# Cross-attention and FFN block: LN2 transposed by DMA from natural layout, codes in eight transfers, new orders

## The chip, the cores and the metric

One core of a Trainium2 chip (trn2) runs the whole kernel in one launch. The metric is device time of that core in microseconds (us). TensorE is PE, VectorE DVE, ScalarE ACT, GpSimd POOL, SyncE SP.

## The reference

x is 8 sequences of 128 rows by 256, ctx 8 by 128 by 128. Cut to what matters, with 16 heads of 128:

```
h = layernorm(x)                                  # LN1
q = rmsnorm(h @ Wq, gq);  k = rmsnorm(ctx @ Wk, gk);  v = ctx @ Wv
x = x + softmax(q k^T / sqrt(128)) v @ Wo
h = layernorm(x)                                  # LN2: over the 256 columns of each row
Wg, Wu, Wd = dequant_nvfp4(packed codes, scales)  # 4-bit codes, a scale per 32, 2048 hidden
x = x + (gelu(h @ Wg^T) * (h @ Wu^T)) @ Wd^T
```

## The kernel before

Every float32 operand of a product is kept as two float16 parts, high and low, and each product is three matmuls (hi hi, lo hi, hi lo) in `three`, lines 1181 to 1183. PE needs operands with the contracted axis on the partitions, so normalised rows are transposed.

**Stages.** The prelude (to about 54 us) loads weights, splits them (ACT the high, DVE or POOL the low part), and builds m = Wv Wo per head (`m_product`). The attention is 32 steps t: batch t // 4, four heads each, in a software pipeline. Step t has a key projection, a query projection, the sums of squares of both (roots by POOL, L417 and L422), scores, exponentials, normalised weights (POOL, L406), their transpose (PE, L1229), the mix with ctx (`mix`) and the output projection. From step 6 on keys are normalised and split in natural layout (L822, L581, L828) and transposed by a DMA of SP (`turn_keys`, L355) into `k_ring`. The FFN is 32 tiles u: `gates_and_ups(u)` (12 matmuls of 512 columns), GELU, product and split by ACT and DVE, `downs(u)` (12 of 256 columns). The first half of batches is needed at u = 0, the second at u = 4 (`first_tile(1)`), then the order alternates.

**LN2.** When a batch b has its four output projections, DVE adds them to x (`add_attention`, L884) and takes moments (L889, L894, L898), POOL the root (L427) and the normalised tile `xn2` in float32 (L433), PE transposes it in two matmuls (`ln2_turn`, L1218) into a PSUM bank of the scores, ACT writes the high part of the transposed tile (`ln2_high`, L605), and DVE the low part (`ln2_low`, L904).

**FFN codes and scales.** All codes are one DMA of 3072 KB (L350) ahead of the first key transpose on SP's queue; scales come in 64 small ones (L362). DVE unpacks codes per chunk (`copy_codes`, L913, then masks and joins), and POOL multiplies by scales (`weights`, L450). For chunks 0 and 1 that is cut into pieces spread over the attention slots (`PIECE_SLOT`), the rest is done in the FFN.

**Order.** Each engine runs its instructions in program order and waits on semaphores. The order is written out by hand for the first slots, and as a loop body over slots s (LEAD = 9 to LAST) for the rest, in which an index like s + 2 says which step a call serves.

## Time and profile before

| | us |
|---|---|
| three runs, median | 337.43 |
| three runs, lowest and highest | 336.38, 337.68 |
| the profiled execution | 336.42 |
| span in that profile | 334.6 |
| PE busy in the span | 315.0 |
| DVE, ACT, POOL busy | 259.0, 224.9, 230.6 |

The span runs from the first to the last instruction; 1.8 us of the profiled execution lie around it. Engines are pipelined, so that busy times of neighbours overlap a little, and a PE that counts as busy need not work at its peak. "Idle before" is charged to what released the engine last.

### The profile page before, as it was taken

The page shows a single profiled execution, that of the slowest core. Times are in us where ns is not written, and L with a number is a line of the kernel's source. Part 1 is how long each engine was busy: PE and PEld are TensorE (multiplying, and loading weights), DVE is VectorE, ACT ScalarE, POOL GpSimd, SP SyncE. Part 2 cuts the span into 40 slices and gives each one's busy share as a digit, 9 for nine tenths or more (in the row PEclk, how much of TensorE's full clock was granted, in tenths as well). Part 3 has the DMA queues.
Part 4 walks back from the last instruction along what each step waited for, and adds up shares of the span by engine and source line. Part 5 has one row for each costly group of instructions (what it writes and reads, how often), then busy time and mean ns, then how long its engine had stood idle before and what let it go on. Part 6 is the DMA issues. An engine that isn't in the chain of part 4 may idle for free.

```text
span 334.6 us, 8211 instructions
## 1 busy us (share of the span) xinstructions
PE 315.0 (94%) x2972; PEld 229.5 (69%) x2972; DVE 259.0 (77%) x542; ACT 224.9 (67%) x557; POOL 230.6 (69%) x227
## 2 busy tenths in 40 slices
PE   1789997999999999999999999999999999999995
PEld 0578785778878877887878866566655556665554
DVE  3899996998998979989999878773578457733443
ACT  3879996989999989999999975142333234323221
POOL 2598996989789999998999997685045807550000
PEclk9999999999999999999999999999999999999999
DMA  7991199154343342534333300000000000000011
GB/s 221 293 405 42 23 335 164 25 104 66 69 76 82 65 102 42 81 65 81 64 81 65 65 2 0 3 1 0 2 0 2 0 0 2 0 2 0 0 65 63
DMA packets 38534, 23.06 MB, mean 69 GB/s; under 512 B 31328, under 2 KB 35552, under 8 KB 38240
## 3 DMA queue, kind: packets, MB, share of 16 engines
q1 hardware_dynamic: 37936, 22.29, 27.5%
q8 instruction: 24, 0.39, 0.5%
q10 hardware_dynamic: 560, 0.26, 0.3%
q14 instruction: 14, 0.11, 0.1%
HBM read 14.16 MB, written 1.05 MB: 45 GB/s over the span
## 4 chain that ended last, share of the span: by engine, by line
PE 59%; DVE 14%; DMA 8%; POOL 7%; issue 6%; ACT 3%; SPq 2%; DVEq 0%; POOLq 0%; ACTq 0%
PE bank L1181 19%; PE bank L1183 19%; PE bank L1182 18%; DMA stage<-packed 3%; DMA stage<-wv_t 3%; PE bank L1229 2%; POOL k_rstd L417 2%; DVE kss L864 2%; POOL pn L406 2%; SPq L315 1%; DVE ffn L822 1%; POOL q_sq_lo L413 1%; DVE q_ring L856 1%; ACT prob L569 1%; DMA x_sb<-x 1%
## 5 line engine op out<-in xcount | busy, mean ns | idle before, releaser
L569 ACT ACTIVATE prob<-bank,neg_top,q_rstd 128x128 f32<-128x128 f32 x128 | 57.2, 476 | 2.6 <-DVE neg_top L839 2.6
L450 POOL TENSOR_TENSOR ffn<-stage,sc_hi 128x512 f16<-128x512 f16 (+1 forms) x30 | 32.2, 1090 | 37.4 <-DVE stage L928 37.4
L621 ACT ACTIVATE prob<-bank 128x512 f32<-128x512 f32 x32 | 19.1, 597 | 52.4 <-PE bank L1183 52.4
L950 DVE SCALAR_TENSOR_TENSOR bank<-bank,prob 128x512 f32<-128x512 f32 x32 | 22.3, 698 | 35.3 <-ACT prob L621 35.3
L1181 PE MATMUL bank<-xt_hi,wq_hi 128*128 128x128 f16 x256 | 45.3, 221 | 3.7 <-DVE q_ring L856 3.0
L1181 PE MATMUL bank<-xt_hi,ffn 128*128 128x512 f16 x128 | 48.5, 379 | 0.0
L1182 PE MATMUL bank<-xt_lo,ffn 128*128 128x512 f16 x128 | 48.5, 379 | 0.0
L1183 PE MATMUL bank<-xt_hi,ffn 128*128 128x512 f16 x128 | 48.5, 379 | 0.0
L1182 PE MATMUL bank<-xt_lo,wq_hi 128*128 128x128 f16 x256 | 45.3, 221 | 0.0
L1183 PE MATMUL bank<-xt_hi,wq_lo 128*128 128x128 f16 x256 | 45.2, 221 | 0.0
L417 POOL TENSOR_TENSOR k_rstd<-kss,mhalf 128x4 f32<-128x4 f32 x32 | 34.0, 1062 | 12.2 <-DVE kss L864 12.0
L422 POOL TENSOR_TENSOR q_rstd<-qms,mhalf 128x4 f32<-128x4 f32 x32 | 39.2, 1226 | 1.4 <-DVE qms L879 1.3
L632 ACT ACTIVATE pt_ring<-bank 128x512 f16<-128x512 f32 x32 | 19.1, 597 | 29.2 <-DVE bank L950 26.7
L1181 PE MATMUL bank<-ffn,pt_ring 128*128 128x256 f16 x128 | 34.9, 273 | 0.2 <-DVE pt_ring L956 0.2
L1181 PE MATMUL bank<-m_hi,u_ring 128*128 128x256 f16 x128 | 34.9, 273 | 0.1
L1183 PE MATMUL bank<-m_hi,u_ring 128*128 128x256 f16 x128 | 34.9, 273 | 0.0
L1182 PE MATMUL bank<-m_lo,u_ring 128*128 128x256 f16 x128 | 34.9, 273 | 0.0
L1182 PE MATMUL bank<-ffn,pt_ring 128*128 128x256 f16 x128 | 34.9, 273 | 0.0
L1183 PE MATMUL bank<-ffn,pt_ring 128*128 128x256 f16 x128 | 34.9, 273 | 0.0
L406 POOL TENSOR_TENSOR pn<-prob,rden 128x512 f32<-128x512 f32 x32 | 33.1, 1036 | 2.2 <-DVE rden L845 2.2
L413 POOL TENSOR_TENSOR q_sq_lo<-q_sq 128x512 f16<-128x512 f32 x32 | 33.8, 1057 | 0.9 <-ACT q_sq L600 0.9
L956 DVE TENSOR_TENSOR pt_ring<-bank,pt_ring 128x512 f16<-128x512 f32 x32 | 22.1, 689 | 13.0 <-ACT pt_ring L632 12.9
(115 smaller groups left out, 987.0 us busy)
## 6 DMA issues: line engine op xcount, KB each, us to landing
stage<-packed SPq DMA_DIRECT2D x1, 3072.0 KB, 11.3
stage<-scales SPq DMA_DIRECT2D x64, 48.0 KB, 2.2
stage<-wq SPq DMA_DIRECT2D x4, 512.0 KB, 5.6
stage<-wo SPq DMA_DIRECT2D x2, 1024.0 KB, 11.2
stage<-wk SPq DMA_DIRECT2D x4, 256.0 KB, 4.3
stage<-wv_t SPq DMA_DIRECT2D x1, 1024.0 KB, 10.9
out<-x_sb SPq DMA_DIRECT2D x8, 128.0 KB, 1.8
x_sb<-x SPq DMA_DIRECT2D x1, 768.0 KB, 7.2
```

What stands on the lines that cost most here:

```text
L406: nc.gpsimd.tensor_tensor(heads(pn[:, t % 2, :]), heads(prob[:, t % 2, :]), rden[:, t % 4, :].unsqueeze(2).broadcast_to([P, HG, T]), ALU.m ...
L413: nc.gpsimd.tensor_tensor(q_sq_lo[:, :], q_sq[:, :], q_sq_hi, ALU.subtract).then_inc(q_sq_split, 1)
L417: nc.gpsimd.tensor_tensor(k_rstd[:, t % 4, :], kss[:, t % 4, :], mhalf[:, 0:HG], ALU.pow).then_inc(k_rstd_done, 1)
L422: nc.gpsimd.tensor_tensor(q_rstd[:, t % 4, :], qms[:, t % 4, :], mhalf[:, 0:HG], ALU.pow).then_inc(q_rstd_done, 1)
L450: ins = nc.gpsimd.tensor_tensor(dst[:, :, k], mags[:, :, k], sc[:, k].unsqueeze(1).broadcast_to([P, 2, b - a]), ALU.mult)
L569: ins = nc.scalar.activation(prob[:, t % 2, h], S_BANK[t % 2][:, h], ACT.Exp, scale=q_rstd[:, t % 4, i:i + 1], bias=neg_top[:, t % 4, i:i ...
L621: nc.scalar.activation(prob[:, u % 2, :], bank[GATE[u % 2]][:, :], ACT.Gelu_apprx_tanh, scale=1.0 / (S_F * S_X)).then_inc(gelued, 1)
L950: nc.vector.scalar_tensor_tensor(out=up[:, :], in0=up[:, :], scalar=S_I / (S_F * S_X), in1=prob[:, u % 2, :], op0=ALU.mult, op1=ALU.mult). ...
L956: nc.vector.tensor_tensor(pt_ring[:, u % 2, 1, :], bank[UP[u % 2]][:, :], pt_ring[:, u % 2, 0, :], ALU.subtract).then_inc(h_lo, 1)
L1181: nc.tensor.matmul(dst, a_hi, b_hi, start=first, stop=False)
L1182: nc.tensor.matmul(dst, a_hi, b_lo, start=False, stop=False)
L1183: return nc.tensor.matmul(dst, a_lo, b_hi, start=False, stop=last)
```

## The change

LN2's normalised tile is scaled by 2^8 through the variance, split into float16 high and low parts in natural layout (`xn2_parts`), and one DMA transpose per batch (`turn_ln2`) writes both parts into `xt`, in which xt_hi and xt_lo now lie side by side. PE's `ln2_turn` is gone. The codes come in eight transfers of 384 KB, the first after the weights, the others between key transposes; chunk c is waited for by `copy_codes(c)`. The loads of the prelude and the orders on all engines are new; in the loop the output projection of a step stands one slot later, POOL's key roots stand further ahead, and POOL's weight pieces stand two steps later.

```
-        xt_hi = sb("xt_hi", [P, KD, B * T], F16)
-        xt_lo = sb("xt_lo", [P, KD, B * T], F16)
+        xt = sb("xt", [P, 2, KD, B * T], F16)
+        xt_hi, xt_lo = xt[:, 0, :, :], xt[:, 1, :, :]
+        xn2_parts = sb("xn2_parts", [P, 2, KD, P], F16)
-        def ln2_view(b):
-            return turn_view(NG * b + 10)
+        def ln2_view():
+            return xn2[:, :].rearrange("p (f two) -> p two f", two=2)
...
             load_ct(0, 2)
             load_wk(0)
+            load_wk(2)
             load_wk(1)
             load_wq(0)
-            load_wk(2)
+            load_wq(1)
+            load_wk(3)
             turn_ctx(0, 0, 2)
-            load_wk(3)
-            load_wq(1)
             turn_ctx(1, 0, 2)
             load_wq(2)
-            load_x()
+            load_ct(2, B)
             load_wo(0)
             load_wv()
             load_wq(3)
-            load_ct(2, B)
+            turn_ctx(0, 2, B)
+            load_x()
             load_wo(1)
-            turn_ctx(0, 2, B)
             turn_ctx(1, 2, B)
...
-            sp.dma_start(codes, packed).then_inc(codes_in, 16)
+            def load_codes(c):
+                cols = slice(CW * c, CW * c + CW)
+                sp.dma_start(codes[:, cols], packed[:, cols]).then_inc(codes_in[c], 16)
+
+            load_codes(0)
...
+            def turn_ln2(b):
+                sp.wait_ge(ln2_lo, b + 1)
+                sp.dma_start_transpose(
+                    xt[:, :, :, T * b:T * b + T].rearrange("p w k t -> p (w k) t"),
+                    xn2_parts[:, :, :, :].rearrange("p w k f -> p (w k f)")).then_inc(ln2_landed, 16)
...
             for t in range(DMA_KEYS, NS):
                 turn_keys(t)
+                if t % 2 == 0 and (t - DMA_KEYS) // 2 + 1 < CH:
+                    load_codes((t - DMA_KEYS) // 2 + 1)
                 if t % 3 == 0 and t // 3 - 2 < CH:
                     load_scales(t // 3 - 2)
+                if t % NG == 1 and t >= 13:
+                    turn_ln2((t - 13) // NG)
+            for b in range((NS - 14) // NG + 1, B):
+                turn_ln2(b)
...
             def ln2_norm_tile(b):
                 pool.wait_ge(ln2_rstd, b + 1)
-                need(pool, ln2_turned, b)
+                need(pool, ln2_lo, b)
...
             for s in range(LEAD, LAST):            # POOL's loop body
-                if batch_end(s - 7):
-                    ln2_norm_tile((s - 7) // NG)
-                if valid(s + 2):
-                    key_root(s + 2)
-                if valid(s):
-                    query_root(s)
-                if batch_end(s - 6):
-                    ln2_root((s - 6) // NG)
-                if valid(s + 1):
-                    square_low(s + 1)
-                if valid(s - 1):
-                    normalise_weights(s - 1)
-                for c, n, h in pieces_at(s - 1):
-                    weights(c, n, P * h, P * h + P)
+                if valid(s + 1):
+                    query_root(s + 1)
+                if batch_end(s - 5):
+                    ln2_root((s - 5) // NG)
+                if valid(s + 2):
+                    square_low(s + 2)
+                if valid(s):
+                    normalise_weights(s)
+                if valid(s + 4):
+                    key_root(s + 4)
+                for c, n, h in pieces_at(s - 2):
+                    weights(c, n, P * h, P * h + P)
+                if batch_end(s - 7):
+                    ln2_norm_tile((s - 7) // NG)
...
             def ln2_high(b):
-                act.wait_ge(ln2_turned, b + 1)
-                nc.scalar.activation(xt_hi[:, :, T * b:T * b + T], ln2_view(b), ACT.Copy,
-                                     scale=S_X).then_inc(ln2_hi, 1)
+                act.wait_ge(ln2_norm, b + 1)
+                need(act, ln2_landed, 16 * b)
+                nc.scalar.activation(xn2_parts[:, 0, :, :], ln2_view(), ACT.Copy).then_inc(ln2_hi, 1)
...
             def ln2_low(b):
                 dve.wait_ge(ln2_hi, b + 1)
-                cols = slice(T * b, T * b + T)
-                nc.vector.scalar_tensor_tensor(out=xt_lo[:, :, cols], in0=ln2_view(b), scalar=S_X,
-                                               in1=xt_hi[:, :, cols], op0=ALU.mult,
-                                               op1=ALU.subtract).then_inc(ln2_lo, 1)
+                nc.vector.tensor_tensor(xn2_parts[:, 1, :, :], ln2_view(), xn2_parts[:, 0, :, :],
+                                        ALU.subtract).then_inc(ln2_lo, 1)
...
             def copy_codes(c):
                 need(dve, joined, 2 * c)
-                if c == 0:
-                    dve.wait_ge(codes_in, 16)
+                dve.wait_ge(codes_in[c], 16)
...
-            def ln2_turn(b):                       # PE: two transposes per batch, removed
...
                 if u == first_tile(1):
-                    pe.wait_ge(ln2_lo, B)
+                    pe.wait_ge(ln2_landed, 16 * B)
```

On DVE at the end of the prelude, around the copy of chunk 0's codes. L913 (L934 in the changed kernel) is `copy_codes(0)`, the q_ring row behind it `queries_low(6)` before and `queries_low(7)` now. Before:

```order
L873 SCALAR_TENSOR_TENSOR u_ring<-bank,u_ring 128x512
L834 TENSOR_REDUCE bank<-bank 128x4
L913 COPY code<-stage 128x768
L856 SCALAR_TENSOR_TENSOR q_ring<-bank,gains,q_ring 128x512
L839 SCALAR_TENSOR_TENSOR neg_top<-bank,q_rstd 128x4
```

Now, from the same `mix_low(1)` on:

```order
L897 SCALAR_TENSOR_TENSOR u_ring<-bank,u_ring 128x512
L858 TENSOR_REDUCE bank<-bank 128x4
L880 SCALAR_TENSOR_TENSOR q_ring<-bank,gains,q_ring 128x512
L888 TENSOR_REDUCE kss<-k_sq 128x4
L869 RECIPROCAL rden<-den 128x4
L863 SCALAR_TENSOR_TENSOR neg_top<-bank,q_rstd 128x4
L873 SCALAR_TENSOR_TENSOR pt_ring<-bank,pt_ring 128x512
L897 SCALAR_TENSOR_TENSOR u_ring<-bank,u_ring 128x512
L818 SCALAR_TENSOR_TENSOR xt<-bank,xt 128x2x128
L846 TENSOR_TENSOR ffn<-bank,k_rstd 128x512
L903 TENSOR_SCALAR qms<-bank 128x4
L852 TENSOR_TENSOR kn<-ffn,kn 128x512
```

The low part of step 6's queries no longer stands behind the copy; that comes two rows below the last one shown, ahead of step 7's.

On SP, the queue that issues nearly all DMAs, in the attention. Before, from the codes on:

```order
L350 DMA stage<-packed 128x6144
L355 DMA_TRANSPOSE k_ring<-kn 128x8x128
L362 DMA stage<-scales 16x768 x8
L355 DMA_TRANSPOSE k_ring<-kn 128x8x128 x3
L362 DMA stage<-scales 16x768 x8
```

Now, behind the key transpose of step 12, with chunks 4 and 5 of the codes and the first LN2 transpose:

```order
L355 DMA stage<-packed 128x768
L376 DMA stage<-scales 16x768 x8
L363 DMA_TRANSPOSE k_ring<-kn 128x8x128
L369 DMA_TRANSPOSE xt<-xn_parts 128x4x128
L363 DMA_TRANSPOSE k_ring<-kn 128x8x128
L355 DMA stage<-packed 128x768
```

The LN2 transpose of a batch stands between two key transposes: keys of steps 14, 18, 22, 26 and 30 are issued behind one.

On POOL in the loop, two slots of which one has LN2's root and the next its tile. q_sq_lo is the low part of the squares, pn the normalised weights, ffn a piece of the FFN weights, xn the LN2 tile. Before:

```order
L417 TENSOR_TENSOR k_rstd<-kss,mhalf 128x4
L422 TENSOR_TENSOR q_rstd<-qms,mhalf 128x4
L427 TENSOR_TENSOR ln_small<-ln_small,mhalf 128x1
L413 TENSOR_TENSOR q_sq_lo<-q_sq 128x512
L406 TENSOR_TENSOR pn<-prob,rden 128x512
L450 TENSOR_TENSOR ffn<-stage,sc_hi 128x2x128
L433 TENSOR_SCALAR xn<-x_sb,ln_small 128x256
L417 TENSOR_TENSOR k_rstd<-kss,mhalf 128x4
L422 TENSOR_TENSOR q_rstd<-qms,mhalf 128x4
```

Now:

```order
L442 TENSOR_TENSOR q_rstd<-qms,mhalf 128x4
L447 TENSOR_TENSOR ln_small<-ln_small,mhalf 128x1
L433 TENSOR_TENSOR q_sq_lo<-q_sq 128x512
L426 TENSOR_TENSOR pn<-prob,rden 128x512
L437 TENSOR_TENSOR k_rstd<-kss,mhalf 128x4
L470 TENSOR_TENSOR ffn<-stage,sc_hi 128x2x128
L442 TENSOR_TENSOR q_rstd<-qms,mhalf 128x4
L433 TENSOR_TENSOR q_sq_lo<-q_sq 128x512
L426 TENSOR_TENSOR pn<-prob,rden 128x512
L437 TENSOR_TENSOR k_rstd<-kss,mhalf 128x4
```

LN2's root and its tile no longer fall within the same seven instructions: the tile now stands two slots behind the root, at the end of a slot, and the key root comes ahead of it.

## Rows read from the trace of the kernel before

**Rows 1.** The page, busy time: engine, us, share of the span, instructions.

```profile
PE 315.0 (94%) x2972; PEld 229.5 (69%) x2972; DVE 259.0 (77%) x542; ACT 224.9 (67%) x557; POOL 230.6 (69%) x227
```

**Rows 2.** Busy time by stretch: from:to, length, each engine's busy us, clock, DMA.

```profile
24.00:50.50 26.50, 25.60 (x304) 21.82 (x302) 25.72 (x59) 26.18 (x76) 25.10 (x24) 1.00 0.43 147
50.50:54.00 3.50, 2.97 (x22) 1.89 (x19) 0.78 (x3) 2.49 (x6) 3.50 (x4) 1.00 1.03 188
81.20:112.00 30.80, 30.80 (x382) 25.66 (x381) 28.88 (x69) 29.97 (x85) 27.07 (x27) 1.00 0.42 79
112.00:180.00 68.00, 66.56 (x824) 54.94 (x822) 63.99 (x147) 64.26 (x177) 65.85 (x67) 1.00 0.38 72
180.00:200.00 20.00, 19.82 (x213) 15.58 (x211) 17.15 (x42) 18.32 (x52) 18.94 (x21) 1.00 0.21 40
210.00:322.30 112.30, 112.30 (x689) 67.23 (x687) 65.94 (x106) 37.41 (x62) 47.53 (x38) 1.00 0.01 4
```

**Rows 3.** DVE in order of time, 50 to 56 us: start, length, line, operation, [idle].

```profile
50.46 0.70 DVE L834 TENSOR_REDUCE bank<-bank 128x4 f32<-128x512 f32 x1
53.87 0.93 DVE L913 COPY code<-stage 128x768 uint16<-128x768 uint16 x1 [2.72 <-DMA stage<-packed]
54.72 0.74 DVE L856 SCALAR_TENSOR_TENSOR q_ring<-bank,gains,q_ring 128x512 f16<-128x512 f32 x1
```

**Rows 4.** DMA issues: what, queue, count, KB each, median us from issue to landing.

```profile
stage<-packed SPq DMA_DIRECT2D x1, 3072.0 KB, 11.3
x_sb<-x SPq DMA_DIRECT2D x1, 768.0 KB, 7.2
k_ring<-kn SPq DMA_TRANSPOSE x26, 3.1
cx_hi<-ct_hi SPq DMA_TRANSPOSE x2, 3.2
cx_lo<-ct_lo SPq DMA_TRANSPOSE x2, 4.1
```

**Rows 5.** DVE in the prelude: moments of x and batch 0's last key sum.

```profile
18.07 0.74 DVE L771 BATCH_NORM_STATS2 stats<-x_sb 128x6 f32<-128x256 f32 x2
18.73 0.68 DVE L864 TENSOR_REDUCE kss<-k_sq 128x4 f32<-128x516 f32 x1
```

**Rows 6.** Groups by line and shape: count, busy us, mean ns, idle before.

```profile
L1218 PE MATMUL bank<-ident,xn 128*128 128x128 f32 x16 | 3.7, 314 | 0.6 <-POOL xn L433 0.6
L904 DVE SCALAR_TENSOR_TENSOR xt_lo<-bank,xt_hi 128x256 f16<-128x256 f32 x8 | 3.3, 416 | 0.0
```

**Rows 7.** The chain that ended last, start and length: weight transposes, an LN2 root.

```profile
86.58 0.44 PE bank L1229 x4
91.83 0.44 PE bank L1229 x4
113.15 0.44 PE bank L1229 x4
118.75 0.83 POOL ln_small L427
130.34 0.44 PE bank L1229 x4
```

**Rows 8.** POOL and DVE in order of time, around 117 and 147 us.

```profile
117.24 0.66 DVE L828 TENSOR_TENSOR kn<-ffn,kn 128x512 f16<-128x512 f32 x1
117.32 1.46 POOL L422 TENSOR_TENSOR q_rstd<-qms,mhalf 128x4 f32<-128x4 f32 x1
...
146.85 1.01 POOL L422 TENSOR_TENSOR q_rstd<-qms,mhalf 128x4 f32<-128x4 f32 x1
```

**Rows 9.** POOL in order of time, 192 to 198 us: pieces ahead of the last weights.

```profile
192.38 0.66 POOL L450 TENSOR_TENSOR ffn<-stage,sc_hi 128x256 f16<-128x256 f16 x1
195.71 0.67 POOL L450 TENSOR_TENSOR ffn<-stage,sc_hi 128x256 f16<-128x256 f16 x1
197.19 1.04 POOL L406 TENSOR_TENSOR pn<-prob,rden 128x512 f32<-128x512 f32 x1 [0.82 <-DVE rden L845]
```

**Rows 10.** One key transpose and the scores that use it, step 13.

```profile
92.10 1.23 SPq L355 DMA_TRANSPOSE k_ring<-kn  x1
96.26 0.22 PE L1181 MATMUL bank<-k_ring,q_ring 128*128 128x128 f16 x1
```

**Rows 11.** Batch 7's LN2 in order of time, and the gates around it.

```profile
212.93 1.22 POOL L433 TENSOR_SCALAR xn<-x_sb,ln_small 128x256 f32<-128x256 f32 x1
214.22 0.49 PE L1218 MATMUL bank<-ident,xn 128*128 128x128 f32 x2
214.55 0.38 PE L1181 MATMUL bank<-xt_hi,ffn 128*128 128x512 f16 x1
214.97 0.38 ACT L605 ACTIVATE xt_hi<-bank 128x256 f16<-128x256 f32 x1
215.72 0.41 DVE L904 SCALAR_TENSOR_TENSOR xt_lo<-bank,xt_hi 128x256 f16<-128x256 f32 x1
218.45 0.38 PE L1181 MATMUL bank<-xt_hi,ffn 128*128 128x512 f16 x1
```

More of the change, by code:

```diff
@@ L149, in xattn_ffn @@
         cx_in = {n: sem(f"{n}_in") for n in ("cx_a", "cx_b")}
-        gains_in, codes_in = sem("gains_in"), sem("codes_in")
+        gains_in = sem("gains_in")
+        codes_in = [sem(f"codes{c}_in") for c in range(CH)]
         scales_in = [sem(f"scales{c}_in") for c in range(CH)]
@@ L635, in _ @@
             split("wk0")
+            split("wk2")
             split("wk1")
@@ L741, in _ @@
                 if valid(s + 2):
-                    queries_high(s + 2)
-                if batch_end(s - 6):
-                    ln2_high((s - 6) // NG)
+                    keys_part_high(s + 2)
+                if valid(s + 3):
+                    square_keys(s + 3)
+                if batch_end(s - 9):
+                    ln2_high((s - 9) // NG)
+                if valid(s - 3):
+                    mix_high(s - 3)
+                if chunk_at(s) is not None:
+                    scales_high(chunk_at(s))
+                if valid(s):
+                    exponentials(s)
                 if s in (NS, NS + 1):
                     gelu(s - NS)
-                if valid(s - 1):
-                    weights_high(s - 1)
-                if valid(s + 3):
-                    keys_part_high(s + 3)
+                if valid(s + 2):
+                    queries_high(s + 2)
+                if valid(s + 2):
+                    square_queries(s + 2)
             for u in range(2, NU):
@@ L968, in _ @@
             split("ct_a")
+            split("wk0")
+            gain()
             ln_means(0)
-            split("wk0")
             ln_variances(0)
-            gain()
+            split("wk2")
             split("wk1")
+            sum_keys(0)
             ln_norm_tile(0)
             ln_norm_tile(1)
-            sum_keys(0)
             split("wq0")
+            sum_keys(1)
+            normalise_keys(0)
             ln_low(0)
-            sum_keys(1)
-            split("wk2")
-            normalise_keys(0)
@@ L982, in _ @@
-            split("wq1")
             normalise_keys(1)
             sum_keys(2)
+            keys_low(0)
+            split("wq1")
             queries_low(0)
-            keys_low(0)
+            sum_keys(3)
+            split("ct_b")
             query_means(0)
+            normalise_keys(2)
+            normalise_keys(3)
+            keys_low(1)
+            row_tops(0)
+            queries_low(1)
+            m_low(0)
+            negate_tops(0)
+            keys_low(2)
+            sum_keys(4)
@@ L1138, in _ @@
+                if chunk_at(s - 3) is not None:
+                    join_codes(chunk_at(s - 3), 1)
+                if batch_end(s - 4):
+                    ln2_moments((s - 4) // NG)
+                if valid(s + 1):
+                    row_tops(s + 1)
+                if s in (NS + 1, NS + 2):
+                    hidden_low(s - NS - 1)
+                if valid(s):
+                    row_sums(s)
+                if valid(s + 2):
+                    queries_low(s + 2)
                 if chunk_at(s - 7) is not None:
@@ L1208, in m_product @@
                 ins.then_inc(m_prod, 1)
-            def ln2_turn(b):
-                pe.wait_ge(ln2_norm, b + 1)
-                need(pe, ln2_lo, b)
-                if b < B - 2:
-                    pe.wait_ge(exps, NG * b + 10)
-                else:
-                    pe.wait_ge(neg_topped, NS)
-                for k in range(KD):
-                    ins = nc.tensor.transpose(ln2_view(b)[:, k, :],
-                                              xn2[:, :].rearrange("p (f two) -> p two f", two=2)[:, k, :],
-                                              ident[:, :])
-                ins.then_inc(ln2_turned, 1)
             def turn_weights(t):
@@ L1458, in _ @@
             mix(6)
[L1459 to L1460 removed]
             for s in range(LEAD, LAST):
+                if s in (NS, NS + 1):
+                    gates_and_ups(s - NS)
+                if valid(s - 4):
+                    project_out(s - 4)
                 if valid(s + 2):
```

407 lines of the change are left out of this document (182 added, 225 removed).

## The prediction, as it was made

> **What bounds the kernel now.** I read the busy line of the page first, then busy time by stretch, then the chain of work that ended last, and last the waits and single instructions at the places that the change touches. PE is busy 94% of the span [rows 1], so only what shortens PE's path, or a stall in it, counts. The stretches tell where PE is really the limit [rows 2]. From 210 to 322.3 us, the FFN, PE is busy all the time and the others 59% or less: nothing in the change touches that stretch except its beginning. From 81.2 to 112 us PE is busy 30.80 of 30.80 us. A slot there takes 91.83 - 86.58 = 5.25 us from one weight transpose to the next [rows 7]. From 112 to 180 us POOL is the fullest, 65.85 of 68 us, and the chain runs through POOL's roots: from 113.15 to 130.34 us are three slots in 17.19 us, where three at 5.25 would be 15.75 [rows 7]. From 24 to 50.5 us DVE (25.72 of 26.50) and ACT are full, and from 50.5 to 54 us DVE stands at 0.78 of 3.50 [rows 2].
>
> **The prelude and the codes.** DVE ends its row maximum at 51.16, then waits 2.72 us for the 3072 KB of codes, copies chunk 0, and only then makes the low part of step 6's queries, at 54.72 [rows 3]. PE, ACT and POOL live on that product. In the changed kernel the first 384 KB are issued when the weights are split, before the key transposes begin. At 3072 KB in 11.3 us [rows 4] they need 11.3 / 8 = 1.4 us, and with the 3.1 us that even a small transposing DMA takes [rows 4] as a fixed part at most 4.5 us. The copy comes a slot later. So the wait goes: -2.7 us. The copy itself is moved, not removed, 0.93 us at the most, and is paid again a slot later; I count no gain from it. PE idles only 0.53 us within those 3.5 us, but it is fed by DVE, which is behind by all of 2.7 us and has no spare time before and after [rows 2].
>
> What is late next? The large load of x now stands behind the first transpose of the later contexts, which waits for DVE's split of them. DVE's last key sum of batch 0 ended at 19.41 before, with 0.74 us of moments ahead of it [rows 5]. The split now follows that sum, so I place it at about 19.7 us, and x is issued behind a transpose of some 1.2 us (the issue time in [rows 10]), about 21 us. It lands between 768 / 3072 x 11.3 = 2.8 us later and the 7.2 us that it took in a full queue [rows 4], so between 23.8 and 28.2 us. DVE asks for it some nine instructions of about 0.6 us after the split, about 24.8 us. The stall is 0 to 3.4 us; the queue is nearly drained by then, so I take a value near the lower end, 0.5 us. Prelude: -2.7 + 0.5 = -2.2 us, with ends -2.7 and +0.7.
>
> **PE's transposes.** Sixteen matmuls on the LN2 tile go. Their mean is 314 ns in a pipeline [rows 6], but what the stream loses to a pair is 214.55 - 214.22 = 0.33 us [rows 11], so 8 x 0.33 = 2.6 us at most. It is all gained only if PE is the limit at each. That is so for batch 0 (about 81 us) and batch 7 (in the FFN). For the others POOL is the limit, and there a shorter PE stream is worth what POOL can follow.
>
> **POOL in the loop.** POOL's instructions are the same. Two pieces of FFN weights of 0.66 and 0.67 us that stood before the last normalised weights [rows 9] now come behind them, since pieces stand two steps later: -1.3 us for what waits for those weights. POOL's idle time from 112 to 200 us is 2.15 + 1.06 = 3.2 us [rows 2]; the new order spreads LN2's root and tile over three slots and puts key roots ahead, which should fill about half of it: -1.5 us. In sum -2.8 us for the loop, PE's transposes in the middle included, since they are the same time seen from PE. Ends: 0, if POOL's own chain keeps its holes, and 2.6 + 1.3 + 1.5 = -5.4. The pieces moved behind come back only if the FFN waits for chunk 1, which I do not expect.
>
> **DVE's low part.** The LN2 low part read a PSUM bank and SBUF; now it reads two SBUF operands. The trace shows what such an operation does beside POOL: while DVE's L828 with two SBUF inputs runs, POOL's root takes 1.46 us, and 1.01 us where none runs beside it [rows 8]. That is 0.45 us for 512 columns, so I estimate 0.22 us for 256, and four of the eight fall in the stretch that POOL limits: +0.9 us, ends 0 and 1.8 (all eight). The operation's own length I leave at 0.42 [rows 6]. The Trainium skill, GPSIMD Engine Reference, section 8 (Key points), says the same as a rule: POOL shares its SBUF interfaces with VectorE, with contention for DVE instructions in a 2-port mode or with two SBUF inputs. By the rule the moved operand costs as above; without it the term would be nothing.
>
> **The queue of SP.** An LN2 transpose is issued ahead of the keys of steps 14, 18, 22, 26 and 30. Those keys are then late by DVE's 0.42 us, SP's 1.23 us [rows 6, 10], and by what a transpose loses directly behind another: 4.1 - 3.2 = 0.9 us [rows 4]. Together 2.55 us. For step 13 the keys land at 92.10 + 3.1 = 95.2 and the scores start at 96.26 [rows 4, 10], 1.06 us to spare. The new order puts more of DVE's work between the keys' low part and the queries' low part (one 0.6 us instruction more, and LN2's own 0.42), so some 2.1 us. The rest, 0.45 us, five times would be 2.2; I take step 13 for a tight one among them and count 0.1 each, +0.5 us. Ends 0 and, if a transpose starts only when the one ahead has landed (3.1 instead of 0.9), 5 x 2.6 = 13.
>
> **The start of the FFN's second half.** Gates of u = 4 start at 218.45 us, 218.12 without PE's pair ahead. ACT and DVE hold LN2's parts of batch 7 in the same places of their orders: the low part ends at 215.72 + 0.41 = 216.13 [rows 11]. Then comes SP's transpose, 3.1 us to landing [rows 4]: 219.2. PE waits there for 219.2 - 218.1 = +1.1 us, and has nothing else to run, since the downs stand behind those gates. Ends 0.2 (half the data, landing in 3.1 - 0.9 = 2.2 us) and 2.1 (4.1 us as for cx_lo).
>
> **The sum.** -2.2 - 2.8 + 0.9 + 0.5 + 1.1 = -2.5 us, from the profiled execution at 336.4: 333.9. The median of the runs is 1.0 above that execution, and from it the same step gives 334.9; I say 334.4.
>
> **Rivals.** (a) More is gained: x is in time, SP's crossings are free, and POOL's holes close. -2.7 - 5.4 + 0.9 + 0.8 = -6.4, so 330.5. For it speaks that PE can run at 5.25 us per slot with the same POOL work [rows 7]; against it that POOL has 3.2 us of holes in all. (b) No change: x lands 2 us late (prelude -0.7), the loop gives only the two pieces and two of PE's pairs (-1.3 - 0.7), DVE and SP cost as above (+1.4) and u = 4 waits 1.1: -0.2, so 336.2, or 337.2 from the median. For it speaks that POOL is full at 97% from 112 to 180 us [rows 2] and has exactly the same work. (c) Slower: the LN2 transpose in SP's one queue holds up the next keys. The price per crossing is the delay less the room: with transposes one after the other, 0.42 + 1.23 + 3.1 - 2.1 = 2.6, five times 13, so -2.2 - 2.8 + 0.9 + 13 + 1.1 = +10, 346. It decides from a loss of about 1 us per crossing, which takes back the gains. Against it speaks the pair cx_hi and cx_lo, issued back to back, of which the second lands only 0.9 us later than the first [rows 4]. (d) The change does not do what it says: PE would still have 16 matmuls more. The order rows show them gone, so I give it nothing.
>
> **How the numbers follow.** The forecast has 0.57, (a) 0.15, (b) 0.18, (c) 0.10. A measurement here can tell about 0.5%, 1.7 us, from no change. The forecast's own range is 332 to 335.7, all of it faster by more than that. Faster is 0.57 + 0.15 = 0.72, same 0.18, slower 0.10. The range that holds 8 in 10 goes from (a) at 330.5 to 338.0, past (b).
>
> **What would show it.** Right: no DVE wait on a packed transfer; the queries' low part of step 6 about 51.5 to 52.5 us; slots of 5.25 us without the 0.33; slots from 112 us on between 5.25 and 5.4; a PE wait of about 1 us ahead of the gates of u = 4, released by the LN2 transpose; the FFN's length after it unchanged. Wrong: DVE waits for x near 25 us by more than 1 us; PE waits for k_ring's transposes at steps 14, 18, 22; POOL's roots and pieces still sum to 5.5 us per slot with no holes, and the chain still runs through them.

## The result, and the profile after

The changed kernel took 335.39 us in the median (334.15 to 337.53), beside 337.48 us (336.28 to 339.40) for the kernel before on the same chip. The ratio is 0.9939 with a 95% interval of 0.9925 to 0.9953, so it is 2.1 us or 0.6% faster. The profiled execution took 335.6 us, its span 333.6. Against the profiled execution of before (336.42, span 334.6) that is only 0.8 to 1.0 us: the profiled execution of before was 1.0 us faster than its own median. Where the two traces are laid side by side below, 1.0 us is to be accounted for, not 2.1.

The page's busy line of the changed kernel, to be read against [rows 1]:

```profile
PE 314.8 (94%) x2956; PEld 226.5 (68%) x2956; DVE 261.8 (78%) x542; ACT 225.0 (67%) x557; POOL 231.3 (69%) x227
```

PE has 16 matmuls fewer, yet only 0.2 us less busy time, and DVE has 2.8 us more for the same number of instructions. Busy time by stretch, in the columns of [rows 2]:

```profile
24.00:50.50 26.50, 24.42 (x253) 19.10 (x251) 22.97 (x59) 22.77 (x64) 22.59 (x22) 0.94 0.33 88
28.00:30.00 2.00, 0.97 (x4) 0.68 (x4) 2.00 (x10) 0.76 (x2) 0.88 (x1) 1.00 1.30 190
30.00:32.00 2.00, 1.61 (x5) 0.48 (x5) 2.00 (x5) 0.60 (x1) 2.00 (x4) 0.63 0.21 42
32.00:34.00 2.00, 2.00 (x7) 1.54 (x7) 2.00 (x4) 1.96 (x8) 2.00 (x2) 0.52 0.00 0
50.50:54.00 3.50, 3.50 (x55) 3.16 (x54) 3.50 (x8) 3.46 (x12) 2.70 (x4) 1.00 0.00 0
81.20:112.00 30.80, 30.80 (x393) 25.91 (x392) 29.78 (x70) 29.76 (x85) 28.25 (x27) 1.00 0.57 116
112.00:180.00 68.00, 66.55 (x809) 53.79 (x808) 66.28 (x150) 64.05 (x176) 66.69 (x66) 1.00 0.45 87
210.00:322.30 112.30, 111.52 (x686) 66.85 (x685) 66.58 (x106) 37.98 (x63) 47.43 (x38) 1.00 0.03 8
```

The hole of 50.5 to 54 us is closed: DVE goes from 0.78 to 3.50 us. A new hole has opened between 24 and 50.5 us, where DVE falls from 25.72 to 22.97 us and ACT and POOL with it. What it is, DVE's own rows show (same columns as [rows 3]), with the low part of step 6's queries as the last one:

```profile
24.25 0.68 DVE L888 TENSOR_REDUCE kss<-k_sq 128x4 f32<-128x516 f32 x1
27.63 0.75 DVE L795 BATCH_NORM_STATS2 stats<-x_sb 128x6 f32<-128x256 f32 x2 [2.70 <-DMA x_sb<-x]
...
54.36 0.73 DVE L880 SCALAR_TENSOR_TENSOR q_ring<-bank,gains,q_ring 128x512 f16<-128x512 f32 x1
```

DVE now waits 2.70 us for x where it waited 2.72 us for the codes before [rows 3]. Of the prelude's gain only 0.36 us is left at step 6 (54.72 to 54.36). SP's queue (first row) and the chain of work that ended last (the others) tell why x is late:

```profile
19.65 1.21 SPq L318 DMA_TRANSPOSE cx_hi<-ct_hi  x1
```

```profile
20.90 6.70 DMA x_sb<-x
27.63 0.75 DVE stats L795 x2
28.38 0.59 DVE m_lo L829
```

x is issued at 20.9 us, behind the transpose that waits for DVE's split, and takes 6.7 us to land. The DMA issues (columns of [rows 4]):

```profile
stage<-packed SPq DMA_DIRECT2D x8, 384.0 KB, 3.7
x_sb<-x SPq DMA_DIRECT2D x1, 768.0 KB, 6.7
k_ring<-kn SPq DMA_TRANSPOSE x26, 3.1
```

The LN2 transposes have a view of their own, by line; they take 1.19 us on SP in the median and 2.4 us to landing:

```profile
L369 SPq DMA_TRANSPOSE xt<-xn_parts x8: 1188/1190/1706, 95.7 to 214.7; - x8
DMA to landing us min/median/max: 2.4/2.4/3.3
```

POOL's and DVE's groups (columns of [rows 6]), first before, then after:

```profile
L422 POOL TENSOR_TENSOR q_rstd<-qms,mhalf 128x4 f32<-128x4 f32 x32 | 39.2, 1226 | 1.4 <-DVE qms L879 1.3
L417 POOL TENSOR_TENSOR k_rstd<-kss,mhalf 128x4 f32<-128x4 f32 x32 | 34.0, 1062 | 12.2 <-DVE kss L864 12.0
L828 DVE TENSOR_TENSOR kn<-ffn,kn 128x512 f16<-128x512 f32 x26 | 19.0, 730 | 0.0
```

```profile
L437 POOL TENSOR_TENSOR k_rstd<-kss,mhalf 128x4 f32<-128x4 f32 x32 | 42.8, 1337 | 7.4 <-DVE kss L888 7.2
L442 POOL TENSOR_TENSOR q_rstd<-qms,mhalf 128x4 f32<-128x4 f32 x32 | 33.0, 1030 | 6.1 <-DVE qms L903 5.7
L852 DVE TENSOR_TENSOR kn<-ffn,kn 128x512 f16<-128x512 f32 x26 | 22.5, 867 | 0.0
L927 DVE TENSOR_TENSOR xn_parts<-xn,xn_parts 128x256 f16<-128x256 f32 x8 | 3.6, 452 | 0.0
```

The root that stands beside DVE's two-operand split is the long one. Before it was the query root (1226 ns), now it is the key root (1337 ns), and the split itself is longer by 137 ns in 26 instances, 3.5 us. The order changed which root pays, and the pair pays more than before: 275 ns more per key root and 196 ns less per query root, 2.5 us over 32 steps. POOL's busy time as a whole is up by only 0.7 us (230.6 to 231.3), since LN2's roots and tiles became shorter (679 to 573 ns and 1385 to 1244 ns, eight of each).

At the start of the FFN's second half the one PE wait for an LN2 transpose, then the chain that leads to it:

```profile
217.38 0.38 PE L1198 MATMUL bank<-xt,ffn 128*128 128x512 f16 x1 [0.78 <-DMA xt<-xn_parts]
```

```profile
212.80 0.61 ACT pt_ring L658
213.43 0.40 DVE pt_ring L977
213.83 0.21 issue
214.04 0.67 DVE xn_parts L927
214.72 2.42 DMA xt<-xn_parts
217.14 0.25 issue
217.38 0.38 PE bank L1198
```

Laid along milestones, all from traces (us; "low part" is the start of DVE's instruction, "gates" that of PE's first matmul):

| | before | after | gain so far |
|---|---|---|---|
| queries' low part of step 6 | 54.72 | 54.36 | 0.36 |
| of step 30 | 185.57 | 184.59 | 0.98 |
| weight transposes of step 30 | 195.80 | 194.09 | 1.71 |
| gates of u = 4 | 218.45 | 217.38 | 1.07 |
| end of the span | 334.6 | 333.6 | 1.0 |

### The profile page after: what moved, and what is told of

Same layout as the page of the kernel before. It is cut to its first block, busy times and chain, and to the rows that moved or that the text cites. A ratio compares the mean times of both kernels' runs of the same rounds, so it can differ in the third digit from the quotient of the medians.

```text
span 333.6 us, 8193 instructions
## 1 busy us (share of the span) xinstructions
PE 314.8 (94%) x2956; PEld 226.5 (68%) x2956; DVE 261.8 (78%) x542; ACT 225.0 (67%) x557; POOL 231.3 (69%) x227
## 4 chain that ended last, share of the span: by engine, by line
PE 66%; POOL 13%; DVE 8%; issue 5%; DMA 5%; ACT 2%; SPq 1%; DVEq 0%; POOLq 0%; ACTq 0%
PE bank L1198 20%; PE bank L1200 20%; PE bank L1199 20%; POOL pn L426 3%; PE bank L1233 3%; POOL q_sq_lo L433 3%; POOL k_rstd L437 3%; POOL q_rstd L442 2%; DMA x_sb<-x 2%; DMA stage<-wk 2%; PE bank L1222 1%; POOL ffn L470 1%; DVE kss L888 1%; DVE kn L852 1%; DMA xt<-xn_parts 1%
## 5 line engine op out<-in xcount | busy, mean ns | idle before, releaser
L1198 PE MATMUL bank<-xt,ffn 128*128 128x512 f16 x128 | 48.5, 379 | 0.8 <-DMA xt<-xn_parts 0.8
L1200 PE MATMUL bank<-xt,ffn 128*128 128x512 f16 x128 | 48.5, 379 | 0.0
L1199 PE MATMUL bank<-xt,ffn 128*128 128x512 f16 x128 | 48.5, 379 | 0.0
L437 POOL TENSOR_TENSOR k_rstd<-kss,mhalf 128x4 f32<-128x4 f32 x32 | 42.8, 1337 | 7.4 <-DVE kss L888 7.2
L1198 PE MATMUL bank<-xt,wq_hi 128*128 128x128 f16 x256 | 44.5, 219 | 0.2 <-DVE xt L818 0.2
L1199 PE MATMUL bank<-xt,wq_hi 128*128 128x128 f16 x256 | 44.5, 219 | 0.0
L1200 PE MATMUL bank<-xt,wq_lo 128*128 128x128 f16 x256 | 44.5, 219 | 0.0
L442 POOL TENSOR_TENSOR q_rstd<-qms,mhalf 128x4 f32<-128x4 f32 x32 | 33.0, 1030 | 6.1 <-DVE qms L903 5.7
L426 POOL TENSOR_TENSOR pn<-prob,rden 128x512 f32<-128x512 f32 x32 | 34.6, 1080 | 0.4 <-DVE rden L869 0.4
```

What stands on the lines that cost most here:

```text
L426: nc.gpsimd.tensor_tensor(heads(pn[:, t % 2, :]), heads(prob[:, t % 2, :]), rden[:, t % 4, :].unsqueeze(2).broadcast_to([P, HG, T]), ALU.m ...
L437: nc.gpsimd.tensor_tensor(k_rstd[:, t % 4, :], kss[:, t % 4, :], mhalf[:, 0:HG], ALU.pow).then_inc(k_rstd_done, 1)
L442: nc.gpsimd.tensor_tensor(q_rstd[:, t % 4, :], qms[:, t % 4, :], mhalf[:, 0:HG], ALU.pow).then_inc(q_rstd_done, 1)
L1198: nc.tensor.matmul(dst, a_hi, b_hi, start=first, stop=False)
L1199: nc.tensor.matmul(dst, a_hi, b_lo, start=False, stop=False)
L1200: return nc.tensor.matmul(dst, a_lo, b_hi, start=False, stop=last)
```

## The experiments

Each was timed beside the kernel before. "Ratio" is to it, with its 95% interval. Experiments 1 to 4 ran on one chip, 5 to 8 on a second, 9 to 11 on a third; of these chips the changed kernel itself was timed on the third only (experiment 11). On the second chip the ratio flatters what is compared: of 15 runs of the kernel before, eight took 337.6 to 337.9 us and seven 338.9 to 340.8, so that a ratio of the medians is 0.0015 to 0.003 higher than the one given. There the medians stand beside it, and experiments 5 to 8 are best compared with each other and by their traces. The milestones of step 6, step 30 and the end are those of the table above. Behind experiment 11 a table lays all traces side by side.

**1. The place of x.** In the changed kernel x is loaded ahead of the transpose that holds it up.

```
             load_wq(3)
+            load_x()
             turn_ctx(0, 2, B)
-            load_x()
```

> The changed kernel with the large load of x issued ahead of the first transpose of the later contexts instead of behind it; nothing else. In the changed kernel DVE waits 2.7 us for x, and PE's granted clock falls to 0.63 and 0.52 just behind that. Theory A (the late x swallowed the gain of the codes' wait): x lands in time, no DVE wait at the moments of x, the clock stays at 1.0, step 6's queries are ready about 3 us earlier than 54.4, and the kernel takes 2 to 4 us less than the changed one, ratio to before about 0.985 (332.3). Rival B (a wait ahead of POOL and PE work that fills it up anyway, or the loop is limited by POOL and takes back what comes early): the wait goes but the time stays within 0.7 us of the changed kernel, 0.993.

Measured: 333.88 us, ratio 0.9881 (0.9855 to 0.9906). Milestones 51.09, 181.31, 330.5. DVE takes the moments without a wait:

```profile
23.77 0.68 DVE L888 TENSOR_REDUCE kss<-k_sq 128x4 f32<-128x516 f32 x1
24.37 0.74 DVE L795 BATCH_NORM_STATS2 stats<-x_sb 128x6 f32<-128x256 f32 x2
```

From the moments to step 6's queries it is 51.09 - 24.37 = 26.72 us here and 54.36 - 27.63 = 26.73 in the changed kernel, and 26.72 to 26.74 in all nine traces with the new orders. When DVE takes the moments of x thus sets the start of the loop. In the profiled execution, the shortest of the six here, it is worth 3.1 us; in the ratios 0.9939 and 0.9914 (experiment 11) against 0.9881 it is 1.1 to 2.0 us, under theory A's 2 to 4 and over rival B's 0.7. The traces differ so much because the wait for x does: the moments stand between 26.2 and 28.7 us in the seven traces with x behind the transpose, at 24.4 and 25.2 in the two with x ahead (this one and experiment 7, where DVE still waits 0.34 us for x).

**2. Codes whole, in the place of the first part.** The changed kernel with one transfer of 3072 KB.

```
-            load_codes(0)
+            sp.dma_start(codes, packed).then_inc(codes_in[0], 16)
...
-                if t % 2 == 0 and (t - DMA_KEYS) // 2 + 1 < CH:
-                    load_codes((t - DMA_KEYS) // 2 + 1)
...
-                dve.wait_ge(codes_in[c], 16)
+                dve.wait_ge(codes_in[0], 16)
```

> The changed kernel with all the codes in one transfer of 3072 KB again, at the place of the first of the eight. Theory A (the place in the queue removed the wait, not the eight parts): issued at about 34 us it lands by 46 us, ahead of the first key transpose at 53 us and of the copy, so the time stays within 0.5 us of the changed kernel. Rival B (the eight parts matter): key transposes and the copy come behind a full transfer and 1 to 3 us are lost.

Measured: 335.01 us, ratio 0.9917 (0.9890 to 0.9943), milestones 52.93, 183.09, 332.9, and no wait of DVE for codes: theory A. The eight parts are not what counts once the transfer is issued earlier and the copy stands a slot later. (Its step 6 is 1.4 us earlier than the changed kernel's because x happened to land earlier; of that 0.8 us is lost again ahead of the weight transposes of step 30, see the table.)

**3. Eight parts alone**, in the kernel before, with its own orders.

```
-            sp.dma_start(codes, packed).then_inc(codes_in, 16)
+            load_codes(0)
...
                 turn_keys(t)
+                if t % 2 == 0 and (t - DMA_KEYS) // 2 + 1 < CH:
+                    load_codes((t - DMA_KEYS) // 2 + 1)
...
-                if c == 0:
-                    dve.wait_ge(codes_in, 16)
+                dve.wait_ge(codes_in[c], 16)
```

> The kernel before with only the codes in eight transfers, the others in the attention between key transposes, as in the changed kernel; all orders as before. Theory A: DVE's wait of 2.7 us for codes goes and with it 2 to 2.7 us of time, ratio 0.992 to 0.994. Rival B: the loop behind it is held by POOL and takes back half or more, ratio 0.996 to 1.0.

Measured: 335.62 us, ratio 0.9956 (0.9933 to 0.9980), so 1.5 us faster, between theory A and rival B. The copy no longer waits. The profiled execution was the longest of the twelve (span 337.1, with a PE wait of 2.97 us for wv_t and a clock of 0.90 from 24 to 50.5 us), so its prelude is not used. Its loop is: from step 6 to step 10 it takes 23.49 us, and 22.14 before. Of the 2.7 us without a wait the old orders give 1.3 back in the first four steps, as rival B has it.

**4. LN2 by DMA alone**, in the kernel before, in its own orders. The parts are made in natural layout in the same places, and SP issues the transpose behind the key transpose of t % 4 == 3.

```
+                if t % NG == 3 and t >= 11:
+                    turn_ln2((t - 11) // NG)
...
-                if batch_end(s - 6):
-                    ln2_turn((s - 6) // NG)
```

> The kernel before with only LN2's normalised tile split in natural layout and transposed by DMA; loads, codes and all orders as before. Theory A (POOL limits the attention from 112 us on): of the 2.6 us of PE's sixteen transposes under 1 us comes back, and the wait at the start of the second half of the FFN costs about 1: ratio 0.999 to 1.002. Rival B (PE limits): 2.6 less 1 us, ratio 0.995.

Measured: 339.35 us, ratio 1.0051 (1.0025 to 1.0076), slower by 1.7 us, more than theory A's range. Step 6 to step 30 takes 130.64 us, 0.2 less than before, for six pairs gone from PE in that stretch. DVE's new operation (the group by line, then batch 7's), and PE at the gates of u = 4:

```profile
L915 DVE TENSOR_TENSOR xn_parts<-xn,xn_parts 128x256 f16<-128x256 f32 x8 | 5.5, 686 | 0.0
```

```profile
217.16 1.24 DVE L915 TENSOR_TENSOR xn_parts<-xn,xn_parts 128x256 f16<-128x256 f32 x1
```

```profile
221.07 0.38 PE L1191 MATMUL bank<-xt,ffn 128*128 128x512 f16 x1 [1.35 <-ACT prob L633]
```

With POOL's pieces beside it (3.86 us for three, from 215.56) the operation takes 1.24 us. Before it took 0.41 [rows 11], also beside such a piece (from 215.53), but with one operand in PSUM. The wait of 1.35 us is put down to ACT, which had long been done, so it is the transpose's: 217.16 + 1.24 + 2.4 us to landing is 220.8. From the weight transposes of step 30 to the end it takes 139.97 us, 1.17 more than before, and 0.38 more from step 30's queries to them: nearly all of its loss.

**5. Downs ahead of the gates of u = 4**, in the changed kernel, to give PE work in that wait.

```
-                gates_and_ups(u)
-                downs(u - 2)
+                if u == first_tile(1):
+                    downs(u - 2)
+                    gates_and_ups(u)
+                else:
+                    gates_and_ups(u)
+                    downs(u - 2)
```

> The changed kernel with PE's downs(2) ahead of the gates of u = 4 instead of behind them; nothing else. Theory A (the 0.78 us that PE waits there for batch 7's LN2 transpose are lost at the end): the downs' 1.3 us cover the wait, PE does not wait for xt, and the time falls by 0.7 to 0.8 us. Rival B (the gates of u = 4 feed ACT and DVE, and delaying them by 0.5 us makes the gates of u = 5 or the downs of u = 3 wait as long): within 0.2 us of the changed kernel.

Measured: 335.02 us, where before took 337.93 on that chip: ratio 0.9889 (0.9864 to 0.9913), of the medians 0.9914. No PE wait for the transpose is left. From the weight transposes of step 30 to the end it takes 138.76 us, and 139.46 to 139.52 in the five traces of kernels with the new orders that have the wait: 0.75 of the 0.78 us come back, as theory A says. Experiment 7 shows the same (138.70). From step 30's queries to the end only 0.35 us show (148.66 against 149.01), because a transfer hides the rest: the key transpose of step 31 took 4.0 us to landing in this trace and 3.0 in the changed kernel's. The trace has another such delay, of DVE behind the key transpose of step 8 (4.8 us to landing), which makes its loop 0.7 us longer and has nothing to do with the edit:

```profile
68.81 0.69 DVE L846 TENSOR_TENSOR ffn<-bank,k_rstd 128x512 f32<-128x512 f32 x1 [0.68 <-DMA k_ring<-kn]
```

**6. Six pairs of PE transposes put back**, into the changed kernel, whose result nobody uses.

```
                 need(pe, pt_lo, t)
+                if batch_end(t - 5):
+                    for k in range(KD):
+                        nc.tensor.transpose(T_BANK[:, T * k:T * k + T], pn[:, t % 2, T * k:T * k + T], ident[:, :])
```

> The changed kernel with two more 128 by 128 float32 transposes on PE ahead of the weight transposes of steps 8, 12, 16, 20, 24 and 28, about where the LN2 pairs stood, their results overwritten. Each pair takes about 0.3 us of PE. Theory A (POOL limits the attention from about 112 us on): only the first one or two pairs show, +0.3 to +0.7 us. Rival B (PE limits, so that the twelve transposes' own time is what the change gave back): +1.8 to +2 us.

Measured: 336.41 us, ratio 0.9929 (0.9902 to 0.9957), of the medians 0.9955. On the same chip it is 1.4 us over experiment 5, whose own part is 0.75. In the traces step 6 to step 30 takes 130.83 us instead of 130.23: 0.1 us per pair, a third of the 0.33 us that it takes from the stream. It is theory A's size, but all of it lies behind step 10 (108.82 us from step 10 to step 30, and 108.15 to 108.21 in the other traces of this order).

**7. Experiments 1 and 5 together.**

> The changed kernel with the load of x ahead of the first transpose of the later contexts and with downs(2) ahead of the gates of u = 4. If both are independent the gains add: 1.5 us from x and 0.8 us from the downs, 333.1, ratio to before 0.986. If the downs give nothing, 333.9, ratio 0.988.

Measured: 333.42 us (332.96 to 333.64), ratio 0.9840 (0.9812 to 0.9869), of the medians 0.9867: the best of all kernels here, 4.5 us under the kernel before on its chip by the medians. That is close to the 333.1 us expected if the gains add.

**8. LN2 by PE in the new orders.** The changed kernel with PE's transposes, in slot s with batch_end(s - 8).

```
-                    turn_ln2((t - 13) // NG)
...
+                if batch_end(s - 8) and s < NS - 1:
+                    ln2_turn((s - 8) // NG)
                 if valid(s - 1):
                     turn_weights(s - 1)
```

> The changed kernel with LN2's tile transposed by PE again (two matmuls per batch ahead of the weight transposes, in a PSUM bank of the scores, parts made from PSUM); loads, codes and the new orders stay. Theory A (the move to DMA gives nothing: PE's spared time lies under POOL's, and the wait for batch 7 and SBUF operands on DVE cost about 1 us): 0 to 1.2 us less than the changed kernel. Rival B (the move is where the change gains): 1 to 2.5 us more. Theory A also says that the new orders alone carry the gain, with the codes.

Measured: 340.43 us, ratio 1.0059 (1.0032 to 1.0085), of the medians 1.0074; that is beyond both theories. PE's waits (engine, line, what for: total, times, longest) name the cause, and one instance shows it:

```profile
PE bank L1225 <- POOL xn L443: 6.3, 6, 1.6
```

```profile
91.65 0.51 PE L1225 MATMUL bank<-ident,xn 128*128 128x128 f32 x2 [0.80 <-POOL xn L443]
```

The new order has POOL make the tile at the end of a slot, and PE, in order, stands still for it. That is a fault of the place, so the next one moves it.

**9. The same, one slot later**, ACT's and DVE's parts likewise.

```
-                if batch_end(s - 8) and s < NS - 1:
-                    ln2_turn((s - 8) // NG)
+                if batch_end(s - 9) and s < NS:
+                    ln2_turn((s - 9) // NG)
```

> The changed kernel with LN2 by PE again (two transposes of the float32 tile into a PSUM bank, parts made by ACT and DVE from there), turned one slot later than in e8, so that the tile is there when PE comes to it. Theory A (the DMA is worth something only because PE, in order, needn't wait for the tile): without that wait it is as the changed kernel, 335 to 336.5 us, no idle PE time ahead of L1225. Theory B (the 0.33 us of each pair is itself the gain): 336.5 to 338, still no idle time ahead of L1225. Theory C (the LN2 chain is disturbed wherever it stands in PE's stream, since the score bank and ACT's and DVE's parts come with it): over 338.5.

Measured: 336.98 us, ratio 0.9970 (0.9949 to 0.9990), 2.1 us over the changed kernel on the same chip (experiment 11). Milestones 54.32, 185.29, 335.9: against experiment 11's 54.12, 184.32, 333.3 it loses 0.8 us in the loop and 1.6 behind step 30. Half of that 1.6 is not LN2's: the scores of step 31 wait for their key transpose, which took 4.5 us to landing and 3.0 in experiment 11. Experiment 2, with LN2 by DMA, has the same 4.5 us and the same loss. From step 6 on and without that the traces differ by 1.6 us. PE's group, its largest wait of the kind, and the scores of step 31 (the wait is put down to nothing that the profile shows):

```profile
L1225 PE MATMUL bank<-ident,xn 128*128 128x128 f32 x16 | 3.6, 304 | 0.6 <-POOL xn L443 0.6
```

```profile
215.50 0.50 PE L1225 MATMUL bank<-ident,xn 128*128 128x128 f32 x2 [0.65 <-POOL xn L443]
```

```profile
192.19 0.22 PE L1188 MATMUL bank<-k_ring,q_ring 128*128 128x128 f16 x1 [0.68 <-issue]
```

In time it is theory B's; but 0.65 us of it is still a wait for the tile, and scores wait another 1.8 us in four instances for DVE's low part of the transposed tile. So the transposes' own time and the waits that they bring both count.

**10. Both parts in the old orders**: experiments 3 and 4 together.

```
+            load_codes(0)
...
+                if t % NG == 3 and t >= 11:
+                    turn_ln2((t - 11) // NG)
```

> The kernel before, its loads and orders kept, with both named parts: LN2 by DMA and the codes in eight transfers. What is then missing to the changed kernel is the order of loads and of all engines. Theory A (the parts add): e3 gave -1.5 us and e4 +1.7 to +1.9, so 337.2 to 337.9 us, ratio 0.999 to 1.002, and the gain of the whole change, 2.1 us, is that of the new orders. Theory B (LN2 by DMA needs the earlier codes to pay): 335.5 to 336.5, near the changed kernel.

Measured: 337.85 us, ratio 1.0022 (0.9995 to 1.0048). The parts add, -1.5 and +1.7, as theory A says. Milestones 52.82, 184.87, 335.5.

**11. The changed kernel once more**, on the chip of experiments 9 and 10.

> The changed kernel itself, for a comparison on the same chip: ratio 0.992 to 0.996, 335 to 336 us. Its prelude should again have the wait for x of 2 to 3.5 us near 25 us and a clock near 0.94 from 24 to 50.5 us; if the clock is 1.0 there this time, the dip is not a fixed cost of the order.

Measured: 334.84 us, ratio 0.9914 (0.9885 to 0.9942), milestones 54.12, 184.32, 333.3. The rows from 24 to 50.5 us, DVE's moments, and the chain into them:

```profile
24.00:50.50 26.50, 24.92 (x263) 19.29 (x262) 24.55 (x62) 24.35 (x67) 24.18 (x23) 1.00 0.36 93
```

```profile
27.39 0.75 DVE L795 BATCH_NORM_STATS2 stats<-x_sb 128x6 f32<-128x256 f32 x2 [1.12 <-DMA x_sb<-x]
```

```profile
22.25 5.12 DMA x_sb<-x
27.39 0.75 DVE stats L795 x2
```

Here x was issued 1.35 us later than in the first trace and landed 0.23 us sooner. DVE waits only 1.12 us because it was itself behind: near 9 us it had waited 2.62 us for the small load of gains, and 1.40 in the first trace. And the clock stood at 1.00, yet from the moments to step 6 it is 54.12 - 27.39 = 26.73 us, as with the clock at 0.94. In this stretch the dip cost nothing.

**All traces by stretch** (us). The columns are: the start of DVE's moments of x; the low part of step 6's queries; from there to step 10's; from step 10's to step 30's; from step 30's to its weight transposes; and from those to the end of the span.

| | moments | step 6 | 6 to 10 | 10 to 30 | 30 to its weights | to the end |
|---|---|---|---|---|---|---|
| before | 18.07 | 54.72 | 22.14 | 108.71 | 10.23 | 138.80 |
| 3, eight transfers | 18.07 | 55.87 | 23.49 | 108.70 | 10.23 | 138.81 |
| 4, LN2 by DMA | 18.73 | 55.98 | 22.14 | 108.50 | 10.61 | 139.97 |
| 10, both | 19.11 | 52.82 | 23.48 | 108.57 | 10.62 | 140.01 |
| changed | 27.63 | 54.36 | 22.02 | 108.21 | 9.50 | 139.51 |
| 11, changed again | 27.39 | 54.12 | 22.02 | 108.18 | 9.50 | 139.48 |
| 1, x early | 24.37 | 51.09 | 22.01 | 108.21 | 9.69 | 139.50 |
| 2, codes whole | 26.20 | 52.93 | 22.01 | 108.15 | 10.35 | 139.46 |
| 5, downs first | 26.66 | 53.40 | 22.76 | 108.18 | 9.90 | 138.76 |
| 7, 1 and 5 | 25.24 | 51.98 | 22.02 | 108.18 | 10.12 | 138.70 |
| 6, spare pairs | 28.66 | 55.40 | 22.01 | 108.82 | 9.55 | 139.52 |
| 8, LN2 by PE | 26.73 | 53.46 | 22.76 | 112.61 | 9.68 | 140.99 |
| 9, one slot later | 27.59 | 54.32 | 22.01 | 108.96 | 10.34 | 140.27 |

A stretch that an edit leaves alone repeats to about 0.06 us, with two exceptions. Steps 6 to 10 take 0.75 us more in 5 and 8, where the key transpose of step 8 was late. With LN2 by DMA in the new orders, step 30 to its weights takes 9.50 to 9.55 us where the key transpose of step 31 landed in 3.0 us, and 9.69, 9.90, 10.12 and 10.35 where that took 3.8, 4.0, 4.3 and 4.5 (experiments 1, 5, 7 and 2). Why these transfers are late in some executions is open.

## Why the prediction was right, and where it was not

**Right**: the sign, the size (334.4 forecast, 335.4 measured), and that the codes' wait goes, the loop gains about 1.4 us, and u = 4 waits. How near the size is owes something to luck: the profiled execution of before, from which I counted, was a short one. On the traces alone the forecast of -2.5 us meets -1.0, and its 335.6 is nearer to rival (b)'s 336.2 than to my 333.9. One step is 1.8 us off, and the others give 0.3 of it back.

**The prelude is the step that failed.** The forecast was -2.7 + 0.5 = -2.2 us; the trace has -0.36. The first term held: no wait for codes is left, and with x early step 6 comes 3.63 us earlier than before (experiment 1). The wrong one is "The stall is 0 to 3.4 us; the queue is nearly drained by then, so I take a value near the lower end". The issue of x (20.90 us) and the time at which DVE asks for it (24.25 + 0.68 = 24.93) came as I had placed them. But the queue was not drained: x took 6.7 us to land, near the 7.2 of [rows 4], and the stall was 2.70, inside the bounds but at their other end. It is what I had named as a sign of being wrong, and what rival (b) had put its prelude on. The price is 26.7 us from the moments to step 6 in all nine traces, so each microsecond of x's delay is one of the kernel's.

**The loop.** I had -2.8 + 0.9 + 0.5 = -1.4 from step 6 to the last weights. The table gives 1.71 - 0.36 = 1.35. That the sum is right is partly chance, since several of its terms are not. 0.62 us of it lie between step 6 and step 30, and 0.73 behind, where I had 1.3 for the two pieces. PE's pairs were sized at up to 0.33 us; experiments 4 and 6 find 0.2 us for six taken away and 0.6 for six put back. In the changed kernel's two traces SP's crossings cost 0, not 0.5. POOL's holes from 112 to 180 us went from 2.15 to 1.31 us, but its work also grew: the same contention with DVE that [rows 8] showed now falls on the key roots (+275 ns each) and off the query roots (-196 ns each). I had placed contention only at LN2's low part, for +0.9 us, and there it is 452 against 416 ns in the mean, and 0.41 us in each of the five instances of the loop. The Trainium skill, GPSIMD Engine Reference, section 8 (Key points), says that POOL and VectorE share SBUF interfaces and contend when a VectorE instruction has two SBUF inputs; the trace agrees, but it is the 512-column split in every step that pays, 730 to 867 ns, not the eight new ones. My slot of 5.25 us was read from one pair of weight transposes; the steps of that kernel take 4.8 to 6.5 us each, and in the mean from step 10 to step 30 it is 5.44 us before and 5.41 now. The contrast of 5.25 with 17.19 / 3 therefore overstated what POOL's limit costs.

**u = 4.** Forecast +1.1; the wait is 0.78, and 1.71 - 1.07 = 0.64 us of gain is lost there. The transpose landed in 2.4 us, near the lower bound of 2.2. Experiment 5 gets it back.

**What the change is worth, taken apart.** The eight transfers gain 1.5 us in the old orders (experiment 3) and nothing measurable in the new (experiment 2). LN2 by DMA costs 1.7 in the old orders (experiment 4) and gains 1.6 (traces) to 2.1 us (medians) in the new ones (experiment 9 against 11), with the reserve that the PE variant's place may not be the best. Both together in the old orders are no gain (experiment 10). So what made the kernel faster is the new orders together with the DMA. Read by stretch from experiment 10 to 11: prelude +1.3 us (x late), steps 6 to 10 -1.46, steps 10 to 30 -0.39, from step 30 to its weights -1.12, behind them -0.53. The old orders run late in the first four steps once the codes come early, and the new ones do not; the twenty steps after them hardly differ.

**The rivals.** (c), SP's queue at 2.6 us per crossing, is refuted: in the changed kernel's traces no key waits behind an LN2 transpose. Its worry was not empty, though. The key transposes of steps 8 and 31 were late in other executions, by up to 1.8 us, and DVE or the scores waited for them, 0.2 to 0.85 us each time; that happens with LN2 by PE too (experiments 8 and 9), so it is not the crossings'. (a) needed x in time and POOL's holes closed. With x early the kernel took 333.88 us, 332.55 in its profiled execution, and (a) had 330.5, so x was not all that it lacked. (Its sum takes 0.8 us for u = 4 where the term was 1.1, without saying why.) (b) was right on x and wrong on the loop, which gained 1.35 us where (b) had 0.6.

**Open.** The two profiled executions differ by 0.8 us, the medians by 2.1. The prelude's DMA timing differs between executions (x was issued at 20.9 and 22.25 us in two of the same kernel), but which part of before's spread comes from it was not tried. The runs' clocks give a hint. With the old order of loads (before and experiments 3, 4 and 10) 45 of 97 runs with a clock on record have a mean of it under 0.998, and on each chip those of before take 0.8 to 1.6 us more in the median than the others; with the new order it is 1 of 78. The one trace of such a run, experiment 3's, has PE waiting 2.97 us for wv_t and then a clock of 0.50. So part of the gain in the medians may be that this wait is gone, which no experiment isolates. Nor was it settled which of the new orders, POOL's or PE's, carries the 1.46 us of steps 6 to 10 and the 1.12 behind step 30.

## What to carry to other kernels

When a wait for one transfer is removed, look for the next transfer on the same queue and take its landing time from a row in a full queue, not from its size. Moving work from an in-order engine to DMA need not pay the time that it took there (here 0.1 us of 0.33 per pair in the loop); the waits that it brings or removes count as much. With an order made for the old way it can cost, and pay in an order drawn for it, so a change tested alone in the old order is not yet judged. When two traces differ in a stretch that the edit left alone, look for a transfer that landed late before giving the difference to the edit.

## What the runs showed of the hardware

- The granted clock fell to 0.63 from 30 to 32 us and 0.52 from 32 to 34 us of the changed kernel, PE's lower level of 1.2 GHz (the higher is 2.4), after PE had been busy 0.97 of the 2 us from 28 to 30 while it waited for what DVE makes behind the moments of x. It stood at 1.00 there in another execution of the same kernel (PE busy 1.92 of those 2 us), and also in experiment 6's trace, where PE was busy only 0.77 of them. At step 6 neither made a difference: 26.73 and 26.74 us from the moments.
- In experiment 3's trace PE was busy 0.17 of the 2 us from 20 to 22 and 0.86 of the next 2, and the clock was 0.58 from 22 to 24 and 0.50 from 24 to 28 us.
- A DVE operation of 256 columns with two SBUF inputs took 0.42 us alone (208.35 in the changed kernel), 0.65 beside the end of one POOL piece of FFN weights (214.04 above), and 1.24 where it began just behind the start of one (experiment 4: 217.16 and 216.97). Beside a POOL root of 1.46 us it took 0.41. With one operand in PSUM it took 0.41 beside a piece [rows 11].
- A DMA transpose of 128x512 float16 within SBUF landed in 2.4 us in the median, one of 128x1024 in 3.1. Half the data saved 0.7 us. The longest key transpose of each trace took 4.8 to 5.6 us.
- The transfer of x, issued 1.35 us later in another execution of the same kernel, landed 0.23 us sooner (5.12 us after its issue, not 6.70). Issued some 9 us earlier, in experiment 1, it took 11.1. Its size and its issue alone do not tell its landing; what moved beside it was not taken apart.
